# Low rank feed-forward with factor pairs multiplied on chip: two full products a token, unrolled batches, a ring of three for gelu

### What does this kernel compute?

```python
D_MODEL, D_FF, RANK = (128, 512, 32)
P = jnp.einsum('bsd,dr->bsr', x, U1)
H = jax.nn.gelu(jnp.einsum('bsr,rf->bsf', P, V1) + b1)
Q = jnp.einsum('bsf,fr->bsr', H, U2)
return jnp.einsum('bsr,rd->bsd', Q, V2) + b2
```

### Which lines change?

The stage first forms w1 = U1 V1 (128 x 512) and w2 = U2 V2 (four pieces of 128 x 128) on TensorE and copies them to SBUF. A unit is then a product with a piece of w1, gelu, and a product with a piece of w2. The output has features on partitions; ScalarE adds b2, and TensorE transposes it back, half a batch at a time. The loops over batches are written out, units are numbered through all batches, and gelu has three PSUM banks and three buffers. ScalarE's copy of the transposed rows no longer reorders them by token.

```diff
+RING = 3
...
+            for b in range(B):
+                if b + 1 < B:
+                    norm.vector(dve, link, b + 1, x, norm.xT_in_psum)
+                if b > 0:
+                    add(b - 1, 1)
+                add(b, 0)
+            add(B - 1, 1)
...
+                nc.scalar.activation(oT[:, h, :], bank(h), ACT.Identity, bias=b2[:, 0:1]).then_inc(oT_ready, 1)
...
+            nc.scalar.copy(w1[:], bank(4)).then_inc(w_ready, 1)
+            nc.scalar.copy(w2[:], bank(5)).then_inc(w_ready, 1)
+            turned(0)
+            for b in range(B):
                 for u in range(2 * nf):
...
+                    g = b * 2 * nf + u
+                    act.wait_ge(h_in_psum, g + 1)
+                    if g >= RING:
+                        act.wait_ge(h_used, g - RING + 1)
+                    nc.scalar.activation(hT[:, g % RING, :], h_bank(g), ACT.Gelu_apprx_tanh,
                                          bias=b1[:, u % nf:u % nf + 1]).then_inc(h_ready, 1)
...
+                    if u == 1 and b > 0:
+                        biased(b - 1, 1)
+                    if u == 5:
+                        biased(b, 0)
+                    if u == 6 and b + 1 < B:
+                        turned(b + 1)
+            biased(B - 1, 1)
...
+            def up(g):
...
+                mm(h_bank(g), w1[:, c * P:(c + 1) * P], xT[:, b % 2, h * BANK:(h + 1) * BANK],
+                   start=True, stop=True).then_inc(h_in_psum, 1)
...
+            def down(g):
...
+                mm(bank(h), w2[:, c * D:(c + 1) * D], hT[:, g % RING, :], start=(c == 0), stop=(c == nf - 1)).then_inc(h_used, 1)
...
+            def turn_back(b, h):
...
+                for j in range(nf):
+                    last = nc.tensor.transpose(ps[:, 7 * BANK + j * P:7 * BANK + (j + 1) * P], oT[:, h, j * P:(j + 1) * P], k.ident[:])
+                last.then_inc(out_in_psum, 1)
...
+            mm(bank(4), u1T[:], v1[:], start=True, stop=True)
+            for c in range(nf):
+                last = mm(ps[:, 5 * BANK + c * D:5 * BANK + (c + 1) * D], u2T[:, c * P:(c + 1) * P], v2[:], start=True, stop=True)
+            last.then_inc(w_in_psum, 1)
             norm.tensor(pe, 0)
...
+            up(0)
+            up(1)
+            for g in range(units):
+                b, u = g // (2 * nf), g % (2 * nf)
+                if g + 2 < units:
+                    up(g + 2)
+                down(g)
+                if u == 1 and b > 0:
+                    turn_back(b - 1, 1)
+                if u == 4 and b + 1 < B:
+                    norm.tensor(pe, b + 1)
+                if u == 5:
+                    turn_back(b, 0)
+            turn_back(B - 1, 1)
```

More of the change, by code:

```diff
@@ L555, in low_rank_ffn, with bank, h_bank @@
     nf = FFL // P
[L556 to L562, removed]
+    u1T, v1, u2T = k.sb("u1T", [RANK, D]), k.sb("v1", [RANK, FFL]), k.sb("u2T", [RANK, FFL])
+    v2 = k.sb("v2", [RANK, D])
+    b1, b2 = k.sb("b1", [P, nf]), k.sb("b2", [D, 1])
+    w1, w2 = k.sb("w1", [D, FFL]), k.sb("w2", [P, FFL])
+    xT = k.sb("xT", [D, 2, T])
+    hT, oT = k.sb("hT", [P, RING, BANK]), k.sb("oT", [D, 2, BANK])
+    chain, loaded = k.sem("chain"), k.sem("loaded")
+    w_in_psum, w_ready = k.sem("w_in_psum"), k.sem("w_ready")
     h_in_psum, h_ready, h_used = k.sem("h_in_psum"), k.sem("h_ready"), k.sem("h_used")
-    q_ready, out_in_psum, x_updated = k.sem("q_ready"), k.sem("out_in_psum"), k.sem("x_updated")
+    oT_ready, out_in_psum, x_updated = k.sem("oT_ready"), k.sem("out_in_psum"), k.sem("x_updated")
     d = k.dram
-    loads = [(u1[:], d["u1"]), (v1[:], d["v1"]), (b1[:], d["b1"].rearrange("(c p) -> p c", p=P)),
-             (u2[:], d["u2"].rearrange("(c p) r -> p c r", p=P)), (v2[:], d["v2"])]
-    pp, qp, op = ps[0:RANK, 2 * BANK:4 * BANK], ps[0:RANK, 6 * BANK:8 * BANK], ps[:, 0:2 * BANK]
+    loads = [(u1T[:], d["u1T"]), (v1[:], d["v1"]), (u2T[:], d["u2T"]), (v2[:], d["v2"]),
+             (b1[:], d["b1"].rearrange("(c p) -> p c", p=P)), (b2[:], d["b2"].rearrange("(p one) -> p one", one=1))]
+    units = 2 * nf * B
+    def bank(n):
+        return ps[:, n * BANK:(n + 1) * BANK]
+    def h_bank(g):
+        return bank(4 + g % RING)
     with nc.Block() as block:
@@ L578, in _ @@
         def _(pool):
-            nc.gpsimd.memset(qT[RANK:RANK + 1, :], 1.0).then_inc(ones_ready, 1)
-            pool.wait_ge(ones_ready, 1)
-            with pool.Fori(0, B + 1) as b:
+            for b in range(B):
                 norm.pool(pool, b)
@@ L586, in _, with add @@
             link = Chain(dve, chain)
+            def add(b, h):
+                dve.wait_ge(out_in_psum, 2 * b + h + 1)
+                rows = x[:, b * T + h * BANK:b * T + (h + 1) * BANK]
+                nc.vector.tensor_tensor(rows, rows, bank(7), ALU.add).then_inc(x_updated, 1)
             norm.vector(dve, link, 0, x)
[L588 to L596, removed]
+            for b in range(B):
[4 more added lines that the diff above has]
+                add(b, 0)
@@ L598, in _, with turned @@
+            add(B - 1, 1)
         @block.scalar
         def _(act):
-            act.wait_ge(loaded, 16 * len(loads))
-            norm.scalar(act, 0, p_in_psum)
-            with act.Fori(0, B) as b:
-                for u in range(2 * nf):
[L604 to L607, removed]
-                                         bias=b1[:, u % nf:u % nf + 1]).then_inc(h_ready, 1)
-                norm.scalar(act, b + 1, p_in_psum)
+            def turned(b):
+                act.wait_ge(norm.xT_in_psum, b + 1)
+                if b >= 2:
+                    act.wait_ge(h_in_psum, (b - 1) * 2 * nf)
+                for h in range(2):
+                    last = nc.scalar.copy(xT[:, b % 2, h * BANK:(h + 1) * BANK], norm.ps[:, h * BANK:(h + 1) * BANK])
+                last.then_inc(norm.xT_ready, 1)
@@ new lines, in biased @@
+            def biased(b, h):
+                e = 2 * b + h
+                act.wait_ge(h_used, (e + 1) * nf)
+                if e >= 2:
+                    act.wait_ge(out_in_psum, e - 1)
+                nc.scalar.activation(oT[:, h, :], bank(h), ACT.Identity, bias=b2[:, 0:1]).then_inc(oT_ready, 1)
+            act.wait_ge(loaded, 16 * len(loads))
+            act.wait_ge(w_in_psum, 1)
+            nc.scalar.copy(w1[:], bank(4)).then_inc(w_ready, 1)
+            nc.scalar.copy(w2[:], bank(5)).then_inc(w_ready, 1)
@@ new lines, in _ @@
+            turned(0)
+            for b in range(B):
+                for u in range(2 * nf):
+                    g = b * 2 * nf + u
[3 more added lines that the diff above has]
+                    nc.scalar.activation(hT[:, g % RING, :], h_bank(g), ACT.Gelu_apprx_tanh,
+                                         bias=b1[:, u % nf:u % nf + 1]).then_inc(h_ready, 1)
+                    if u == 1 and b > 0:
[4 more added lines that the diff above has]
+                        turned(b + 1)
@@ L613, in _ @@
             mm = nc.tensor.matmul
+            def up(g):
+                b, u = g // (2 * nf), g % (2 * nf)
+                h, c = u // nf, u % nf
+                if u == 0:
+                    pe.wait_ge(norm.xT_ready, b + 1)
+                if g >= RING:
+                    pe.wait_ge(h_ready, g - RING + 1)
+                mm(h_bank(g), w1[:, c * P:(c + 1) * P], xT[:, b % 2, h * BANK:(h + 1) * BANK],
+                   start=True, stop=True).then_inc(h_in_psum, 1)
+            def down(g):
+                b, u = g // (2 * nf), g % (2 * nf)
+                h, c = u // nf, u % nf
+                pe.wait_ge(h_ready, g + 1)
+                if c == 0 and b > 0:
+                    pe.wait_ge(oT_ready, 2 * (b - 1) + h + 1)
+                mm(bank(h), w2[:, c * D:(c + 1) * D], hT[:, g % RING, :], start=(c == 0), stop=(c == nf - 1)).then_inc(h_used, 1)
@@ L614, in _ @@
+            def turn_back(b, h):
+                e = 2 * b + h
+                pe.wait_ge(oT_ready, e + 1)
+                if e >= 1:
+                    pe.wait_ge(x_updated, e)
+                for j in range(nf):
+                    last = nc.tensor.transpose(ps[:, 7 * BANK + j * P:7 * BANK + (j + 1) * P], oT[:, h, j * P:(j + 1) * P], k.ident[:])
+                last.then_inc(out_in_psum, 1)
             pe.wait_ge(loaded, 16 * len(loads))
-            pe.wait_ge(ones_ready, 1)
+            mm(bank(4), u1T[:], v1[:], start=True, stop=True)
@@ new lines, in _ @@
+            pe.wait_ge(w_ready, 2)
+            up(0)
+            up(1)
+            for g in range(units):
+                b, u = g // (2 * nf), g % (2 * nf)
+                if g + 2 < units:
[8 more added lines that the diff above has]
+            turn_back(B - 1, 1)
@@ L2232, in layout @@
     m["wgate"], m["wup"], m["wdown"] = a["L0_ffn_w_gate"], a["L0_ffn_w_up"], a["L0_ffn_w_down"]
-    m["u1"], m["v1"], m["b1"], m["u2"] = a["L1_ffn_U1"], a["L1_ffn_V1"], a["L1_ffn_b1"], a["L1_ffn_U2"]
-    m["v2"] = np.concatenate([a["L1_ffn_V2"], a["L1_ffn_b2"][None]], 0)
```

(2 more changed lines are left out.)

### What did one profiled run look like?

The page is one execution under the profiler, slowest core; times in us unless marked ns, Lnnn a source line. Parts: engine busy times, 40 slices in busy tenths (PEclk is TensorE's granted clock), DMA queues, the critical chain, the costliest instruction groups (busy, mean ns, idle before and its releaser), DMA issues. The chain is left out here.

```text
span 4811.6 us, 56081 instructions
## 1 busy us (share of the span) xinstructions
PE 3094.9 (64%) x15053; PEld 1564.9 (33%) x15053; DVE 3218.8 (67%) x7537; ACT 2275.0 (47%) x5548; POOL 1570.7 (33%) x3722
## 2 busy tenths in 40 slices
PE   3544566666634435666666666666668648999868
PEld 2323232222223312333333343333342213444322
DVE  4667688797876767777777777777733366666432
ACT  1111434343311137777777787777732104555621
POOL 0000355373600016666666566666620000000000
PEclk8666788888867656666666666666665558999955
DMA  1000000000000010000000000000000022222000
GB/s 44 0 0 0 13 0 0 0 0 0 0 0 7 17 33 14 15 15 17 15 17 15 16 15 16 16 15 14 12 23 2 15 70 31 31 31 31 11 2 17
DMA packets 61250, 71.16 MB, mean 15 GB/s; under 512 B 30379, under 2 KB 33709, under 8 KB 60653
## 3 DMA queue, kind: packets, MB, share of 16 engines
q1 hardware_dynamic: 60880, 67.32, 6.5%
HBM read 52.05 MB, written 14.68 MB: 14 GB/s over the span
## 5 line engine op out<-in xcount | busy, mean ns | idle before, releaser
L1910 ACT ACTIVATE unused<-score,point 128x256 uint8<-128x256 f32 (+7 forms) x1152 | 682.1, 594 | 18.4 <-POOL point L1635 18.1
L1921 ACT ACTIVATE pT<-banks 128x512 f32<-128x512 f32 (+3 forms) x768 | 365.4, 477 | 374.5 <-PE banks L1716 373.8
L714 POOL TENSOR_TENSOR gain<-du,b_now 128x1024 f32<-128x1024 f32 x128 | 413.0, 3247 | 215.7 <-DVE state L767 133.6
L128 POOL TENSOR_TENSOR rstd<-vare,minus_half 128x8 f32<-128x8 f32 x38 | 62.3, 1639 | 1257.8 <-DVE vare L120 1257.8
L866 PE MATMUL banks<-seen,ident 128*128 128x512 f32 x512 | 310.7, 740 | 208.2 <-DVE seen L773 208.2
L1779 DVE TENSOR_SCALAR_CACHE_REDUCE score<-banks 128x256 f32<-128x256 f32 (+3 forms) x992 | 425.5, 451 | 17.9 <-PE banks L1686 15.4
L1647 POOL TENSOR_TENSOR below<-score,pen 128x256 f32<-128x256 f32 (+7 forms) x512 | 421.0, 845 | 36.9 <-DVE pen L1809 24.9
L767 DVE TENSOR_TENSOR_SCAN state<-decay,gain 128x1024 f32<-128x1024 f32 x128 | 406.9, 3217 | 24.6 <-POOL gain L714 12.0
L1399 DVE TENSOR_REDUCE best<-banks 128x1 f32<-128x512 f32 (+3 forms) x512 | 289.6, 588 | 195.2 <-PE banks L1304 97.7
L1420 ACT ACTIVATE pT<-banks 128x256 f32<-128x256 f32 (+7 forms) x512 | 325.5, 651 | 200.1 <-PE banks L1329 124.2
L1713 PE MATMUL banks<-qh,kh 86*128 86x512 bf16 (+3 forms) x768 | 325.1, 424 | 138.5 <-ACT rows L1930 100.8
(11 more groups left out here) (323 smaller groups left out, 6705.6 us busy)
## 6 DMA issues: line engine op xcount, KB each, us to landing
qh<-q_parts SPq DMA_DIRECT2D x576, 16.0 KB
kh<-k_parts SPq DMA_DIRECT2D x576, 16.0 KB
qh<-q_parts SPq DMA_DIRECT2D x144, 64.0 KB
kh<-k_parts SPq DMA_DIRECT2D x144, 64.0 KB
q_parts<-qs SPq DMA_DIRECT2D x8, 768.0 KB, 3.8
k_parts<-ks SPq DMA_DIRECT2D x4, 768.0 KB, 3.7
pair_sums<-sums_now SPq DMA_DIRECT2D x64, 36.0 KB, 1.5
sums<-pair_sums SPq DMA_DIRECT2D x1, 2304.0 KB, 9.9
```

The lines of the kernel that those rows point to most:

```text
L714: nc.gpsimd.tensor_tensor(gain[:, c, :], du[:, c, :], b_now[:, slot, :], ALU.mult).then_inc(gain_ready, 1)
L1910: last = nc.scalar.activation(unused[:, at], score[i % BUFFERS][:, at], ACT.Sign, bias=bias[:, r:r + 1], accum_out=signs[:, i % CLASSES, r ...
L1921: nc.scalar.activation(pT[:, pT_at[u]:pT_at[u] + q1 - q0], slot(t)[:, 0:q1 - q0], ACT.Exp, scale=1.0 / SHRINK).then_inc(tile_read, 1)
```

### How long did it take before?

| what | value |
|---|---|
| time, median of three | 4804.59 us (4801.34 to 4806.73) |
| profiled execution: time, span | 4813.71 us, 4811.6 us |
| low rank stages, first vector instruction | 3620.14 us and 4628.57 us from the start |
| last addition to x of the second one | starts at 4802.69 us, 1.22 us long |
| TensorE busy in the span | 3094.9 us (64%) |
| VectorE, ScalarE busy | 3218.8 us (67%), 2275.0 us (47%) |
| mean granted TensorE clock of the span | 0.724 |

### What was predicted before the run?

TensorE was taken to bound both low rank stages, at clock 0.54. Four batches save 99 us, plus 5 at the end, less 12: 92 us a stage, 184 in all, 4621 us; predicted 4622, range 4598 to 4690.

### Faster or slower?

The changed kernel takes 4610.7 us (median of four runs, 4608.7 to 4612.06) beside 4805.66 us for the kernel before on the same chip: a ratio of 0.96, 95% interval 0.9584 to 0.9615. The profiled execution took 4611.64 us, its span is 4609.5 us. The gain of 195 us lies in the two low rank stages. From the first vector instruction to the end of the last addition to x, the first went from 173.3 to 77.1 us and the second from 175.3 to 76.4 us, 195.1 us together. (The two profiled executions lie 202 us apart; the other 7 us are in the parts the change does not touch, mostly the block between the two stages, 835.2 and 828.7 us.)

The account below looks back on a forecast made before the run.

Parts of the forecast that it names:

- the whole step from 1.92 to 0.86 us: Low rank stages: a 512-column product falls from 1.92 to 0.86 us because the full array is granted the high clock.
- about 7 us a batch at the low clock: Low rank stages: without u1 and v2 products, with eight added transposes, a batch costs 34.2 us instead of some 41.
- another 5 us at a stage's end: End of each low rank stage: about 5 us saved, with no copy of qT and no products with v2.
- The reason given for the clock: Low rank stages: clock 0.54 looks like that of a thinly filled array; 128 by 128 products get the high clock.
- 92 us a stage: Each low rank stage: 99 us saved in batches, plus 5 at the end, less some 12; 184 us in all.
- 4 x 24.7 = 99 us: Each low rank stage: its four batches save 24.7 us each, from some 41 to 16.3 us a batch.
- 16.3: One batch of a changed low rank stage: 16 x 0.86 us of products plus about 2.5 us of transposes.
- The allowance of 12 us a stage: Each low rank stage: some 12 us taken off the gain for a slow start and small waits.
- the ring of three: Changed low rank stages: a 16.3 us batch exceeds ScalarE's and VectorE's work, so three buffers should hide it.
- The feared case: Low rank stages: clock stays low, VectorE's 10 us exposed, batch 44 us not 41, near 4830 us; slower 0.02.

### Why was the prediction right, and where its reason was not?

**Main cause.** The two stages got 195 us shorter mostly because the same number of 512-column products now runs with full shapes and at twice the clock. A product cost 1.92 us in the kernel before, at a granted clock of 0.5, and costs 0.86 us now, at 1.00. Over the 64 products of a stage that is about 68 of the last stage's 98.9 us, some 54 of them from the clock. Zero padding alone, which made the old kernel's products 128 by 128 and left its loops and waits as they were, took the program from 4807 to 4689.9 us, 117 of the 195 us.

**The size of the clock's share.** The prediction put the whole step from 1.92 to 0.86 us down to the clock. Part is something else. Full products at the low clock, in the first 3 us of a changed stage, load weights 0.85 us apart, so one costs 1.70 us. The clock is therefore worth about 0.84 us a product, 54 us a stage. The other 0.22 us, some 14 us a stage, is what 32-row and 32-column products in turn cost beyond full ones; at the high clock a pair took 2.03 us in place of 1.72.

**Work that went away.** The prediction dropped the products with u1 and v2, their copies and waits, and added eight transposes: about 7 us a batch at the low clock. That holds. The rest of the last stage's 98.9 us, 31 us, is mostly this: the products with u1 and the wait behind them took 4.4 to 4.9 us in each batch, those with v2 4.1, and what came in, eight transposes back, takes 0.86. The prediction took off another 5 us at a stage's end. The end, from the last product to the last addition, did go from 6.8 to 2.2 us, but 4.1 of that is the last batch's products with v2, which the batches had counted already.

**The reason given for the clock was half wrong.** The step was that a thinly filled array is what the low clock looks like, and that a full one is granted the high clock. The second half holds: the changed stages are at 1.00 within 5 us of their first unit. The first does not hold as said. With the changed order kept and the products cut back to 32 rows and 32 columns, the clock stayed at 0.50 for 24 us in one stage and 45 us in the other, and then at 1.00 for 58 and 47 us of the same thin products; the program took 4668.9 us. So in these runs thin products kept a clock that was high, in an order without waits. What raised it there is open: in both stages it rose behind full-array transposes, but twelve earlier ones in the last stage had left it low, and in the kernel before it also rose three times in or just behind the products with u1, which fill only 32 columns. The kernel before did reach 1.00 in its transposes in each batch, and lost it in the products with v2, with weight loads of 0.33 us. With these replaced by full ones, the clock held through them, one batch in each stage kept it throughout, and the program took 4742.7 us beside 4807.5. In the six other batches it fell within 3 us behind the wait of 1.3 us for VectorE's copy of pT. That the wait did this is not shown: in the zero-padded kernel the same wait, five times, was passed at a clock of 1.00 that stayed, so the wait can do it at most together with the thin products around it. The change did both things at once: it filled the array, and it removed the products with v2 and the wait. Either alone gets a large part (padding 117 us; the order with thin products 138 us, of which some 60 are the work that went away, estimated from the 31 us of the last stage), and the two parts overlap.

**Thin rows and thin columns.** Cutting only the first product to 32 rows held the clock at 0.50 for 26 us of the last stage; cutting only the second to 32 columns left it there for 5 us. The second run says nothing on thin columns before the rise, because its first three products were full and the clock rose with them. Whether rows and columns count differently was not settled.

The Trainium skill, in "TensorE: Matmul & The Clock Gate" (Part 1), says that the clock is set by how busy TensorE has lately been, at half rate or full rate. The two levels agree with this trace. Busy time as the profile shows it is not enough here: the kernel before was busy 39.42 of 41 us at a clock of 0.54.

**Why the time came out 11 us below the forecast.** The forecast was 4622 us, from 92 us a stage; it was 96.2 and 98.9. The gain that the prediction worked out from its batches, 4 x 24.7 = 99 us, was near by itself: from its first product with u1 to its last addition the old last stage took 162.7 us (4 x 41 = 164), and from its first product with w1 the new one took 64.8 (4 x 16.3 = 65.2). The 5 us at a stage's end were counted twice. The allowance of 12 us a stage for a slow start and small waits was too large: the clock was up 3.5 and 4.8 us after the first unit, which cost about 2 us (an estimate, from half the speed over that time), and TensorE waited for nothing between its units. The two errors have opposite signs and leave 7 us a stage, somewhat more than the 11 us missed in all. A batch took 15.49 us, not 16.3, mostly because its transposes cost 1.73 us, not 2.5.

**The ring.** The prediction let the ring of three hide gelu. With a ring of two the kernel took 4613.2 us, the same. A unit's gelu takes 0.69 us and has the time of two products, 1.72 us.

**The other side.** The feared case, a clock that stays low with VectorE's work exposed, did not come near: VectorE is busy 18.39 of 58 us in the last stage, and TensorE waits for it nowhere between the units.

### What carries over to other kernels?

Where TensorE is busy all the time, read its granted clock before counting its work: a factored product that does less arithmetic in 32 rows can cost more than the full one, since the columns that stream through are the same and the clock may be half. Then look at the timeline for where the clock falls (here in a stretch of short products filled by their weight loads, and often behind a wait of 1.3 us between thin products) and for what stood ahead of its rise; filling the array with zeros and taking out the interruptions are separate remedies that can be tried alone. Before two trial kernels are compared, check which products had run when the clock rose. Two buffers were enough here, where the order leaves two products, 1.72 us, for a gelu of 0.69 us.

### What was not expected of the hardware?

- The clock depends on what came before: the same stream of thin products ran 45 us at 0.50 and then 47 us at 1.00 in one stage.
- Neighbouring products of different shapes cost more than alike ones: at the high clock a pair took 2.11 us with 32 rows and 128 in turn (4588.71 to 4590.82 us of the kernel with 32 rows in its products with w1), 2.03 with 32 rows and 32 columns in turn, 1.72 with full ones. The Trainium skill, in "TensorEngine Tiling (Array Packing)" (Key Properties), says that a change of the tiling mode drains TensorE. That would be of this kind; the trace shows the price, 0.15 to 0.2 us a product, and not the reason.
- The sixteen records of the products with v2 took 4.1 to 4.2 us in every batch, though the granted clock fell from 1.00 in their midst; their weight loads took 0.33 us each, where a full product's took 0.19 us at the high clock and 0.34 at the low one. As many full records took 2.05 us.
